# Retention's score-times-value product: float32 on 32-column weight tiles in place of split 16-bit parts

**Trace summary.** One profiled execution on the slowest core, in us unless ns is written; L12 is line 12 of the kernel. 1 busy time (PEld: TensorE's weight loads), 2 busy tenths in 40 slices (PEclk: granted clock), 3 DMA queues, 4 the chain that ended last, 5 costly groups with the idle time before them and its releaser, 6 DMA issues.

```text
span 359.1 us, 7944 instructions
## 1 busy us (share of the span) xinstructions
PE 276.5 (77%) x3122; PEld 215.6 (60%) x3129; DVE 234.7 (65%) x666; ACT 133.8 (37%) x273; POOL 137.2 (38%) x171
## 2 busy tenths in 40 slices
PE   0699899998984888989999988676799997980000
PEld 0367779998974556655878854444577775760000
DVE  2799949797997677697687578778635331120594
ACT  1678373333422276626554440000223322210445
POOL 7055141667357310000022210002778778665250
PEclk9999589896989799999999879998599999695555
DMA  8400000000004700000010331000001010200303
GB/s 237 192 0 4 2 2 4 5 4 3 4 2 150 319 2 1 1 2 0 0 41 22 91 87 7 2 1 2 17 6 22 6 14 1 21 0 0 117 0 117
DMA packets 17556, 13.50 MB, mean 38 GB/s; under 512 B 5776, under 2 KB 16656, under 8 KB 17136
## 3 DMA queue, kind: packets, MB, share of 16 engines
q1 hardware_dynamic: 13808, 12.30, 10.5%
q0 software_dynamic: 3712, 0.70, 1.9%
HBM read 10.48 MB, written 4.52 MB: 42 GB/s over the span
## 4 chain that ended last, share of the span: by engine, by line
PE 21%; DVE 16%; issue 8%; POOL 8%; DMA 4%; ACT 4%; POOLq 0%; ACTq 0%; DVEq 0%
POOL acc_dram L590 4%; POOL QT L579 4%; PE ring L617 3%; PE ring L833 3%; PE ring L819 2%; DMA acc_dram<-PB,idx 2%; DVE stats L1385 2%; PE ring L882 2%; DVE P L1559 1%; PE ring L927 1%; PE ybank L833 1%; DVE VZB L1598 1%; ACT KD L1172 1%; PE ybank L936 1%; DVE KD L1663 1%
## 5 line engine op out<-in xcount | busy, mean ns | idle before, releaser
L590 POOL DMA_INDIRECT acc_dram<-PB,idx x24 | 37.0, 1541 | 13.2 <-issue 6.9
L579 POOL DMA_INDIRECT QT<-rows_dram,idx x24 | 24.6, 1027 | 43.7 <-DVE idx L1610 37.0
L701 PE MATMUL ybank<-PB,VZB 128*128 128x64 bf16 x768 | 33.8, 207 | 3.0 <-DVE PB L1269 3.0
L701 PEld LDWEIGHTS ybank<-PB,VZB 128*128 128x128 bf16 x768 | 33.1, 110 | 3.9 <-DVE PB L1269 3.3
L1087 ACT CAST PB<-P 128x512 bf16<-128x512 f32 x32 | 19.8, 618 | 30.4 <-DVE P L1336 30.4
L513 POOL TENSOR_TENSOR SM<-SR,C 128x128 f32<-128x128 f32 x28 | 14.8, 530 | 36.9 <-DVE SR L1355 18.4
L560 POOL TENSOR_TENSOR GT<-QD,mv 128x512 f32<-128x512 f32 x3 | 3.1, 1042 | 62.7 <-DVE mv L1388 62.7
L1165 ACT ACTIVATE M<-ring,VC 128x320 f32<-128x320 f32 x11 | 5.8, 527 | 54.1 <-PE ring L927 54.1
L668 PE MATMUL ring<-QT,BIG 32*128 32x64 bf16 x768 | 23.6, 194 | 1.8 <-DVE P L1336 1.3
L1623 DVE TENSOR_SCALAR PB<-ring,QT 128x128 f32<-128x128 f32 (+1 forms) x17 | 5.9, 349 | 28.8 <-PE ring L938 28.8
L1336 DVE TENSOR_TENSOR P<-ring,M 128x512 f32<-128x512 f32 x32 | 21.8, 683 | 4.5 <-PE ring L668 4.5
(11 more groups left out here) (280 smaller groups left out, 701.5 us busy)
## 6 DMA issues: line engine op xcount, KB each, us to landing
BIG<-ew_dram SPq DMA_DIRECT2D x2, 2048.0 KB, 10.2
W<-w_dram SPq DMA_DIRECT2D x1, 1124.0 KB, 8.7
X<-x_dram SPq DMA_DIRECT2D x4, 256.0 KB, 6.1
KD<-acc_dram SPq DMA_DIRECT2D x4, 256.0 KB, 3.7
out_dram<-HT SPq DMA_DIRECT2D x4, 256.0 KB, 2.3
rows_dram<-GT SPq DMA_DIRECT2D x3, 256.0 KB, 2.4
acc_dram<-GT SPq DMA_DIRECT2D x3, 256.0 KB, 2.8
VC<-vec_dram SPq DMA_DIRECT2D x1, 656.0 KB, 9.6
```

Of the source, the lines that this page charges most:

```text
L579: nc.gpsimd.indirect_dma_start(out=XE[0:CH[c], e % XS, c, :], out_offset=None, in_=rows, in_offset=bass.IndirectOffsetOnAxis(ap=idx[0:CH[c ...
L590: nc.gpsimd.indirect_dma_start(out=acc, out_offset=bass.IndirectOffsetOnAxis(ap=idx[0:CH[c], e, c:c + 1], axis=0), in_=YE[0:CH[c], 3 * (e ...
L701: last = nc.tensor.matmul(y, VS[:, u % 2, i, wv, r, :], PP[:, wp, HG * (u % 2) + g, at:at + CS], start=(c % TC == 0 and r == wv == wp == 0 ...
```

**Old kernel.**

- median time: 358.59 us (357.87 to 359.5)
- profiled execution: 360.88 us, its span 359.1 us
- mean granted TensorE clock: 0.874 of full speed
- TensorE busy: 276.5 us (77%), 3122 matmul instructions
- VectorE busy: 234.7 us (65%)
- ScalarE busy: 133.8 us (37%)
- GpSimd busy: 137.2 us (38%)
- first score matmul to last value product: about 32 to 112 us of the span

**Computes.**

```python
B, T, D = 4, 512, 128;  H = 16;  d = D // H        # 16 heads of 8
def step(S, qkv_t):                                # S: (B, H, d, d)
    q_t, k_t, v_t = qkv_t
    S = gamma[None, :, None, None] * S + k_t[..., :, None] * v_t[..., None, :]
    o_t = jnp.einsum('bhd,bhde->bhe', q_t, S)
    return (S, o_t)
y = _group_norm(scan(step, S0, (q, k, v)), gn_w, gn_b)
x = x + (sigmoid(h @ Wg.T) * y) @ Wo.T
```

**Change tried.** The masked scores and the values stay float32. A pair of heads is one float32 matmul in place of three bfloat16 ones. Its weight tile has 32 columns, those of its group of four heads, and its output is the 32 partitions of that group in `ybank`; the loop now goes over the four groups inside, so that neighbouring matmuls write different partitions. The cast by ScalarE, the subtraction by VectorE, and the split of the values are gone. VectorE writes the masked scores straight into one of the eight slots of `PB`. GpSimd spreads float32 values with four copies a unit in place of eight, and clears a quarter of the buffer.

```diff
-        def strips(u, half, part, head):
-            base = VS[CS * head:CS * head + CS, u % 2, half, part, 0, DH * head:DH * head + DH]
-            chunk = SC // 2 * 2 * NPAIR * D
-            return bass.AP(base.tensor, base.offset, [list(base.ap[0]), [chunk, SC // 2], [D + 2 * DH, NPAIR],
+        def strips(u, half, head):
+            base = VS[CS * head:CS * head + CS, u % 2, half, 0, 0, DH * head:DH * head + DH]
+            return bass.AP(base.tensor, base.offset, [list(base.ap[0]), [2 * 32, SC // 2 * HG], [32 + 2 * DH, 2],
                                                       [1, DH]])
...
-            nc.gpsimd.memset(VZ, 0.0).then_inc(sem("vz_zero"), 1)
+            nc.gpsimd.memset(VZ[:, 0, :], 0.0).then_inc(sem("vz_zero"), 1)
...
-                for part in range(2):
-                    for half in range(2):
-                        for head in range(2):
-                            src = VP[CS * half:CS * half + CS, part, 2 * u:2 * u + 2, :].rearrange(
-                                "p t (r a e) -> p t r a e", a=2, e=DH)[:, :, :, head, :]
-                            nc.gpsimd.tensor_copy(strips(u, half, part, head), src).then_inc(sem("vz_ready"), 1)
+                for half in range(2):
+                    for head in range(2):
+                        src = V[CS * half:CS * half + CS, 2 * u:2 * u + 2, :].rearrange(
+                            "p t (g r a e) -> p (t g) r a e", g=HG, a=2, e=DH)[:, :, :, head, :]
+                        nc.gpsimd.tensor_copy(strips(u, half, head), src).then_inc(sem("vz_ready"), 1)
...
-            def v_rest(b):
-                nc.gpsimd.tensor_tensor(VP[:, 1, tiles(b), :], V[:, tiles(b), :], VP[:, 0, tiles(b), :],
-                                        ALU.subtract).then_inc(sem("vlo_ready"), 1)
...
-                for r in range(NPAIR):
-                    g = r // 2
-                    if i == 0 and r % 2 == 0:
-                        pe.wait_ge(sem("plo_ready"), HG * u + g + 1)
-                    for wv, wp in PARTS:
-                        at = (2 * i + r % 2) * CS
-                        last = nc.tensor.matmul(y, VS[:, u % 2, i, wv, r, :],
-                                                PP[:, wp, HG * (u % 2) + g, at:at + CS],
-                                                start=(c % TC == 0 and r == wv == wp == 0),
-                                                stop=(r == NPAIR - 1 and wv == 1))
+                for rr in range(2):
+                    at = (2 * i + rr) * CS
+                    for g in range(HG):
+                        if i == rr == 0:
+                            pe.wait_ge(sem("p_ready"), HG * u + g + 1)
+                        last = nc.tensor.matmul(y[32 * g:32 * g + 32, :], VS[:, u % 2, i % 2, i // 2, 2 * g + rr, :],
+                                                PB[:, HG * (u % 2) + g, at:at + CS],
+                                                start=(c % TC == 0 and rr == 0), stop=(rr == 1))
...
-                nc.scalar.copy(VP[:, 0, tiles(b), :], by_tile(bank(("v", b))[:])).then_inc(sem("vhi_ready"), 1)
...
-                    nc.scalar.copy(PP[:, 0, n % 8, :], P32[:, n % 3, :]).then_inc(sem("phi_ready"), 1)
...
-            def score_rest(n):
-                dve.wait_ge(sem("phi_ready"), n + 1)
-                tt(PP[:, 1, n % 8, :], P32[:, n % 3, :], PP[:, 0, n % 8, :], ALU.subtract).then_inc(
-                    sem("plo_ready"), 1)
...
-                        if n >= 3:
-                            dve.wait_ge(sem("plo_ready"), n - 2)
-                        tt(P32[:, n % 3, :].rearrange("p (i c) -> p i c", i=SC),
+                        if u >= 2 and g == 0:
+                            dve.wait_ge(sem("av_done"), SC * (u - 1))
+                        tt(PB[:, n % 8, :].rearrange("p (i c) -> p i c", i=SC),
```

More of the change, by code:

```diff
@@ L327, in decoder_layer @@
         KP = YG[:].rearrange("p s c -> p (s c)").bitcast(BF16).rearrange("p (s w n) -> p s w n", s=2, w=2)
[L328 to L332, removed]
+        VS = VZ[:, 0, :].rearrange("p (u h k r d) -> p u h k r d", u=2, h=2, k=SC // 2, r=NPAIR)
         R = QD[:].rearrange("p (t d) -> p t d", d=D)
@@ L486, in _ @@
         def _(pool):
-            nc.gpsimd.memset(VZ, 0.0).then_inc(sem("vz_zero"), 1)
+            nc.gpsimd.memset(VZ[:, 0, :], 0.0).then_inc(sem("vz_zero"), 1)
             pool.wait_ge(sem("vz_zero"), 1)
             def spread_v(u):
-                pool.wait_ge(sem("vlo_ready"), u // SB + 1)
+                pool.wait_ge(sem("v_ready"), u // SB + 1)
                 if u >= 2:
                     pool.wait_ge(sem("av_done"), SC * (u - 1))
-                    pool.wait_ge(sem("vz_ready"), 8 * (u - 1))
-                for part in range(2):
-                    for half in range(2):
-                        for head in range(2):
-                            src = VP[CS * half:CS * half + CS, part, 2 * u:2 * u + 2, :].rearrange(
-                                "p t (r a e) -> p t r a e", a=2, e=DH)[:, :, :, head, :]
-                            nc.gpsimd.tensor_copy(strips(u, half, part, head), src).then_inc(sem("vz_ready"), 1)
-                            pool.wait_ge(sem("vz_ready"), 8 * u + 4 * part + 2 * half + head + 1)
+                    pool.wait_ge(sem("vz_ready"), 4 * (u - 1))
+                for half in range(2):
[3 more added lines that the diff above has]
+                        nc.gpsimd.tensor_copy(strips(u, half, head), src).then_inc(sem("vz_ready"), 1)
+                        pool.wait_ge(sem("vz_ready"), 4 * u + 2 * half + head + 1)
             def mask_state(c):
@@ L514, in mask_state @@
                     sem("state_ready"), 1)
-            def v_rest(b):
-                pool.wait_ge(sem("vhi_ready"), b + 1)
-                pool.wait_ge(sem("v_ready"), b + 1)
-                nc.gpsimd.tensor_tensor(VP[:, 1, tiles(b), :], V[:, tiles(b), :], VP[:, 0, tiles(b), :],
-                                        ALU.subtract).then_inc(sem("vlo_ready"), 1)
-            v_rest(0)
             spread_v(0)
             spread_v(1)
-            for b in range(1, NB):
-                v_rest(b)
             for u in range(NS):
@@ L693, in retained @@
                     nc.tensor.matmul(y, SM[:, (c - 1) % 4, :], QD[:, c * CS:(c + 1) * CS], start=True, stop=False)
-                pe.wait_ge(sem("vz_ready"), 8 * (u + 1))
-                for r in range(NPAIR):
-                    g = r // 2
-                    if i == 0 and r % 2 == 0:
-                        pe.wait_ge(sem("plo_ready"), HG * u + g + 1)
-                    for wv, wp in PARTS:
-                        at = (2 * i + r % 2) * CS
-                        last = nc.tensor.matmul(y, VS[:, u % 2, i, wv, r, :],
-                                                PP[:, wp, HG * (u % 2) + g, at:at + CS],
-                                                start=(c % TC == 0 and r == wv == wp == 0),
-                                                stop=(r == NPAIR - 1 and wv == 1))
+                pe.wait_ge(sem("vz_ready"), 4 * (u + 1))
+                for rr in range(2):
[6 more added lines that the diff above has]
+                                                start=(c % TC == 0 and rr == 0), stop=(rr == 1))
                 last.then_inc(sem("av_done"), 1)
@@ L1105, in _ @@
             rms2_rstd(2)
-            act.wait_ge(sem("plo_ready"), HG * NS)
             silu(0)
@@ L1339, in _ @@
                                sem("p_ready"), 1)
[L1340 to L1343, removed]
                     for c in range(SC * u, SC * u + SC):
```

**After the run.** The edit cost 1.8% of the run time.

The changed kernel takes 364.85 us (median of 4 runs, 363.9 to 366.14); the kernel before takes 359.04 us (median of 4, 357.87 to 363.61). The ratio is 1.0175, with a 95% interval of 1.0125 to 1.0225: slower by more than 1%, where faster was forecast. The profiled execution of the changed kernel took 364.48 us, its span is 362.7 us.

A forecast was written before the change was run, and what follows sets the result against it. TensorE was taken to set the pace between 44 and 116 us; savings of 8, 2, 3.0 and 2 us make 15, less 2 to 3 held back, about 12.5 us off 358.6: 346 us, range 338 to 353 us.

The forecast's parts named there:

- The shorter value products: TensorE's value products, each chunk: eight float32 matmuls take 0.45 us for 0.70; 0.25 us saved a chunk, 8 us over 32.
- the reserve for array modes: 2 to 3 us held back for array mode changes at each state matmul and masks and states coming closer to the path.
- The column groups overlap: TensorE's value products: float32 matmuls on four column groups work side by side, 0.54 us a chunk instead of 2.16 us.
- The feared case: TensorE's value products: column groups do not overlap, a chunk grows by 1.46 us; slower by over 0.5% had chance 0.07.
- The price of that case: Whole kernel if the column groups do not overlap: 358.6 + 47 = 405 us.
- The milder figure: Whole kernel without overlap, if small weights at least halve the cost of each value product: near 375 us.
- The waits: TensorE's waits end: 3.0 us for VectorE's subtraction in the stretch, about 2 us for masked banks at the first unit.
- The step that failed: TensorE's stretch: about 2 us more saved because part runs at a low clock, 0.66 granted from 80 to 90 us.

**Why the prediction was wrong.**

The prediction said 346 us, faster by 12.5 us: 8 us from TensorE's shorter matmuls, 2 us more because part of the stretch runs at a low clock, 3 and 2 us from waits that end, less 2 to 3 us for changes of array mode and for masks and states. The measured time is 364.85 us, 1.75% more than before.

**The main cause is TensorE's clock.** From the second unit's scores to the last value product TensorE sets the pace. Before the change the chip granted 0.84 of full speed there, after it 0.62; between about 69 and 112 us of the span it stayed at the lower of its two levels (1.2 of 2.4 GHz) without a break. At that level the 96 score matmuls of a unit, which the change leaves alone, take 4.59 us in place of 2.60, and the products of a chunk 1.20 us in place of 0.73. At full clock the stretch would have shrunk from about 64 to about 54 us (an estimate from the durations at both levels); at 0.62 it lasts 78.0 us in place of 74.4. That the clock is the cause, and not something that comes with it, was shown by adding useless work: with 24 bfloat16 matmuls with 128x128 weights more in each chunk, 22 us of TensorE at full clock, the stretch ran at 0.93 and lasted 80.4 us, only 2.4 us more, and the changed kernel took 365.37 us, the same as without them. With 8 more the clock stayed at 0.59 and the kernel took 377.55 us.

- *The shorter value products.* Taken as 0.45 us a chunk, they measured 0.36. The state's float32 matmul, for which nothing but the reserve for array modes was set aside, grew from 0.25 to 0.37 us beside them, some 3 us over the kernel. Together a chunk fell by 0.22 us at full clock (0.95 to 0.73), where 0.25 us was forecast before that reserve. Right in mechanism and nearly in size.
- *The column groups overlap.* The feared case, no overlap and 2.16 us for a chunk's eight products, did not come: on four groups of 32 columns they take 0.36 us. The Trainium skill, "TensorEngine Tiling (Array Packing)", Key Properties, states that tiles work independently and in parallel, and that a change of tiling mode drains the engine. The trace agrees with the first as far as it goes: on 128-column tiles the same eight products took 1.79 us, and 24 bfloat16 products took 0.29 us on four groups and 0.70 us at full width. A drain is not seen by itself in any run here; the 0.12 us that the state's matmul grew is where it would show.
- *The price of that case* was too low. It was put at 405 us with 2.16 us a chunk. The kernel with 128-column float32 tiles needed less, 1.79 us a chunk at full clock, and yet took 431.72 us, at a granted clock of 0.63 in the stretch. The milder figure, 375 us if each product costs half, does not follow from its own terms either: 8 times 0.135 us is 1.08 us, 0.38 us a chunk more than before, 12 us in all, which gives 371 us.
- *The waits.* Forecast as 3 us in the stretch and about 2 us at the first unit. TensorE's idle time in the stretch fell from 3.3 to 0.1 us, and the stretch begins 1.0 us earlier. That term was there, and was given back with the rest.
- *The step that failed* is the one on the clock: "about 2 us more because part of the stretch runs at a low clock". It took the clock of before as given, and even as a source of gain. The clock was a result of the work that the change removes: without the 24 dense matmuls a chunk it was 0.62, with 24 put back 0.93. The trace of before held a hint: 0.66 from 80 to 90 us was seen, but not asked about. The falls of its clock at about 81 and 100 us came beside waits of TensorE of 1.1 and 1.8 us, but another, from 64 to 67 us, came with TensorE busy all the time, among the value products. The windows view of the kernel before:

```profile
62.00:64.00 2.00, 2.00 (x61) 1.83 (x56) 2.00 (x5) 0.65 (x2) 0.00 (x0) 1.00 0.03 8
64.00:66.00 2.00, 2.00 (x38) 2.00 (x35) 2.00 (x4) 1.21 (x2) 0.75 (x1) 0.51 0.00 0
```

  So the old stretch held its full clock only in part even while it was busy. And the strongest counter-case was looked for in overlap alone.

Which half of the change loses the clock has no simple answer. The bfloat16 parts kept but written by 32-column tiles gave 0.60 in the stretch and 366.44 us, though a chunk's 24 products then took 0.29 us. Float32 kept but on full-width tiles gave half clock from about 88 to 175 us. Each alone is enough. What all the slow-clock forms share is that a chunk has fewer full-width 16-bit matmuls than the 24 of before; what in them keeps the clock up was not tried and stays open.

The Trainium skill, "TensorE: Matmul & The Clock Gate", Part 1, says that the low clock is the default and that activity releases it. The runs agree in that added dense work brought the clock back. The same page, under "Why this matters for your kernels", advises against idle gaps in TensorE's work to avoid drops in the middle of a kernel. Here the absence of gaps was not enough: the changed kernel ran at 0.62 with TensorE busy for 77.89 of 77.95 us.

Had the clock been kept without added work, the changed kernel would take about 365.4 - 22 = 343 us. This is an estimate from the run with 24 more matmuls a chunk, whose stretch ran at 0.93, not a measured time.

**What to carry to other kernels.**

A change that makes TensorE's work thinner (fewer full-width matmuls, narrow tiles side by side, float32 for 16 bits) must be costed at the clock that it will itself be granted, not at that of the kernel before. Where the profile before already shows the clock fall inside a busy stretch, put among the outcomes a case in which the change makes the fall last and the slower clock takes back the whole gain. In the trace after, compare instructions that the change left alone, here the scores at 2.60 and 4.59 us: they tell shorter work from a slower clock. A stretch's length times its granted clock is a first look at the same, but it overstates how far the work shrank where instructions do not take twice as long at half the clock.

**What the runs showed of the hardware that was not expected.**

- The granted clock stayed at half for some 43 us, from about 69 to 112 us of the span, with no wait on TensorE. The windows view of the changed kernel:

```profile
60.00:68.00 8.00, 8.00 (x256) 7.25 (x253) 6.01 (x15) 0.50 (x2) 3.93 (x8) 1.00 0.02 4
70.00:80.00 10.00, 10.00 (x173) 8.76 (x174) 6.46 (x14) 0.00 (x0) 1.36 (x3) 0.50 0.01 2
```

  Both rows hold mostly scores, key-value products and value products. The second, at half the clock, gets through 173 matmul instructions in 10 us where the first gets through 256 in 8.
- Half the clock did not mean twice the time: the scores of a unit took 1.8 times as long, a chunk's narrow products with the state's matmul 1.6 times (0.73 and 1.20 us).
- More work can take less time: 24 useless matmuls a chunk gave 365.37 us where 8 gave 377.55 us.
- On four column groups 24 bfloat16 products took 0.29 us and 8 float32 ones 0.36 us at full clock, so for TensorE the three bfloat16 parts on narrow tiles are no dearer than float32.
- The float32 matmul of the state, 128 columns wide, takes 0.36 to 0.37 us between products on 32-column tiles, 0.25 us between full-width bfloat16 ones and 0.22 us between full-width float32 ones (71.02 to 71.24 us in the kernel with 128-column float32 tiles).
